# The two-choice expert feed-forward rebuilt: raw transposed rows against centred weights, inner columns on partitions, scores made in the tail of the stage ahead

**Profiler page.** The page is one execution under the profiler, slowest core; times in us unless marked ns, Lnnn a source line. Parts: engine busy times, 40 slices in busy tenths (PEclk is TensorE's granted clock), DMA queues, the critical chain, the costliest instruction groups (busy, mean ns, idle before and its releaser), DMA issues. The chain is left out here.

```text
span 1893.2 us, 27972 instructions
## 1 busy us (share of the span) xinstructions
PE 1501.6 (79%) x9134; PEld 815.3 (43%) x9134; DVE 1083.7 (57%) x2375; ACT 938.9 (50%) x2167; POOL 372.6 (20%) x538
## 2 busy tenths in 40 slices
PE   4895757999999495883899999994883958999768
PEld 4354643555555383872222222223773532222345
DVE  6575431333334526215988898957214758878466
ACT  3454334445444253223687878783222236777522
POOL 0230530000000171771311010000671001110000
PEclk7796777999999796996899999996896978999979
DMA  2002534020200455554121111003453023330000
GB/s 71 5 1 62 172 116 114 5 67 1 67 1 1 127 153 170 158 140 116 44 58 43 37 44 35 1 1 101 136 151 119 0 77 88 78 79 1 1 1 22
DMA packets 96046, 126.01 MB, mean 67 GB/s; under 512 B 14612, under 2 KB 65684, under 8 KB 95404
## 3 DMA queue, kind: packets, MB, share of 16 engines
q1 hardware_dynamic: 86252, 105.19, 19.5%
q0 software_dynamic: 7936, 16.27, 3.3%
q10 hardware_dynamic: 1728, 2.88, 0.8%
HBM read 87.49 MB, written 36.80 MB: 66 GB/s over the span
## 5 line engine op out<-in xcount | busy, mean ns | idle before, releaser
L2090 DVE TENSOR_REDUCE MAXI<-psum 128x2 f32<-128x1024 f32 x384 | 457.0, 1219 | 91.2 <-PE psum L1897 88.6
L2007 ACT ACTIVATE EX<-psum 128x512 f32<-128x512 f32 x768 | 412.6, 605 | 107.0 <-PE psum L1918 106.9
L1918 PE MATMUL psum<-QM,KM 64*128 64x512 bf16 x768 | 227.4, 383 | 32.4 <-ACT EX L2007 21.6
L2389 PE MATMUL psum<-EX,N 128*128 128x512 f32 x512 | 238.6, 609 | 0.0
L2451 ACT ACTIVATE EX<-psum 128x512 f32<-128x512 f32 x256 | 149.3, 599 | 174.1 <-PE psum L2381 174.1
L1897 PE MATMUL psum<-KM,QS 64*128 64x512 bf16 x768 | 184.3, 401 | 35.9 <-DMA QS<-parts 20.8
L1928 PE MATMUL psum<-EX,VST 128*32 128x512 f32 x1536 | 203.1, 604 | 1.0 <-ACT OT L2021 1.0
L1214 PE MATMUL psum<-m_XT,m_W 128*128 128x128 f32 x992 | 144.5, 292 | 30.1 <-DVE m_XT L1438 24.0
L1445 DVE TENSOR_SCALAR m_Y<-psum 128x128 f32<-128x128 f32 x124 | 36.1, 291 | 219.6 <-DMA y<-m_Y,m_ROWS 141.6
L2500 DVE COPY OT<-psum 128x512 f32<-128x512 f32 x64 | 44.3, 692 | 187.1 <-PE psum L2389 187.1
L1918 PEld LDWEIGHTS psum<-QM,KM 64*128 64x128 bf16 x768 | 56.6, 94 | 217.5 <-ACT EX L2007 155.8
(11 more groups left out here) (319 smaller groups left out, 2129.3 us busy)
## 6 DMA issues: line engine op xcount, KB each, us to landing
m_W<-in_w_dram SPq DMA_DIRECT2D x124, 256.0 KB
parts<-PART SPq DMA_DIRECT2D x36, 256.0 KB, 2.4
m_DOWN<-in_w_dram SPq DMA_DIRECT2D x32, 256.0 KB, 4.6
parts<-PART SPq DMA_DIRECT2D x12, 384.0 KB, 2.6
parts<-PART SPq DMA_DIRECT2D x36, 128.0 KB, 2.1
rows<-N SPq DMA_DIRECT2D x16, 256.0 KB, 3.2
N<-y SPq DMA_DIRECT2D x16, 256.0 KB, 4.3
QS<-parts SPq DMA_DIRECT2D x32, 128.0 KB, 3.8
```

The costliest lines, as they stand in the source:

```text
L1918: pe.matmul(bank_of(("score", n, i)), KM[r, buf, g, m, kt * P:(kt + 1) * P], QM[r, n % 2, MAPS[at] // slots, :], start=True, stop=True).th ...
L2007: act.activation(EX[:, n % 2, kt, MAPS[j], :], bank_of(("score", n, i)), ACT.Exp, scale=SM_SCALE).then_inc(S["exp"].sem, 1)
L2090: dve.tensor_reduce(MAXI[:, n % 2, qt, columns], pair(i), AX, ALU.max, negate=True).then_inc(S["reduced"].sem, 1)
L2389: last = pe.matmul(banks[4 + j], N[:, n // per_b * TB + kt, :], EX[:, n % 2, kt, j, :], start=kt == 0, stop=kt == TB - 1)
```

**Starting point.**

| what | us |
|---|---|
| median of 3 runs (lowest, highest) | 1893.79 (1889.36, 1898.24) |
| the profiled execution / its span | 1894.98 / 1893.2 |
| share of the span: PE, DVE, ACT busy | 79%, 57%, 50% |
| first of the two stages: moments done / scores read / first scale / moments of the next stage done | 1448.0 / 1461.7 / 1472.0 / 1534.8 |
| last stage: moments done / scores read / first scale / last hidden values | 1805.2 / 1817.7 / 1828.3 / 1883.2 |
| issue of the final store / end of the span | 1888.9 / 1893.2 |

**Task.**

```python
def _L3_ffn_ref(x, gate_w, w1, w2, w3):
    TOP_K = 2
    ...
    logits = xf @ gate_w
    scores = jax.nn.softmax(logits, axis=-1)
    top_scores, top_idx = jax.lax.top_k(scores, TOP_K)
    scale = jnp.zeros((T, E), dtype=x.dtype).at[jnp.arange(T)[:, None], top_idx].set(top_scores)
    xs = scale.T[:, :, None] * xf[None, :, :]
    h = jax.nn.silu(jnp.einsum('etd,edh->eth', xs, w1)) * jnp.einsum('etd,edh->eth', xs, w3)
    y = jnp.einsum('eth,ehd->etd', h, w2)
    out = y.sum(axis=0)
    return out.reshape(B, S, D)
...
    x = x + 0.5 * _L3_ffn_ref(_layernorm(x, axis=-1), ...)
    x = x + _L3_attn_ref(_layernorm(x, axis=-1), ...)
    x = x + 0.5 * _L3_ffn_ref(_layernorm(x, axis=-1), ...)
```

**Change tried.**

- The sixteen tiles of raw X are turned, and scored against router weights from which the mean over the channels is taken, at the end of the stage ahead (score_ahead and take_ahead, which the other routed stages already use). The row normalisation of this stage goes; the reciprocal root is multiplied into the scores and into the choice weights.
- w1 and w3 are centred once, in the first of the two stages, by a matmul each; they are loaded during the second attention.
- The projection now has the weights stationary: for each batch and each of four groups of 128 inner columns, inner columns lie on partitions and 512 tokens on the free axis. No turn of the hidden values and no copy of nT remain. The choice weights, now needed along the free axis, are split into three bf16 parts, turned by bf16 matmuls (columns), copied (CT), spread over 128 partitions by one bf16 matmul per unit (expand), and copied by ScalarE to SBUF (CX).
- VectorE scales unit u+1 before it finishes the hidden values of unit u; the residual is added once a batch; in the first stage the next stage's moments are partly taken between units.
- The last stage stores X batch by batch; the final store block goes.
- The loops over tiles on the device become straight code.

The diff, cut to its core (of the rewritten ffn3 only the new side is shown; its old side is in the listing above):

```diff
-        routed = {3: 1, 5: 1, 6: 2, 8: 2}
+        routed = {3: 1, 5: 1, 6: 2, 8: 2, 9: 3, 11: 3}
...
-        k.store()
+        if upto - 1 not in (9, 11):
+            k.store()
...
+    def load_f3(self, sp):
+        rload = self.semaphore_of("f3_weights")
+        for dst, name in ((self.f3w, "f3w"), (self.f3d, "f3d"), (self.f3sel, "f3sel")):
+            sp.dma_start(dst[:], self.a[name]).then_inc(rload.sem, 16)
+        self.f3asked = True
+
+    def store_batch(self, sp, b):
+        t = slice(b * TB, (b + 1) * TB)
+        sp.dma_start(self.out[:, t, :], self.X[:, t, :]).then_inc(self.semaphore_of("stored").sem, 16)
...
-    def route(self, weights, counted, loaded, sync, FIX):
...
@@ -1521,176 +1454,268 @@
...
+        asked = self.f3asked
+        kept = self.f3kept
+        self.f3kept = True
         stage = ExitStack()
+        PARTS = self.scratch("f3parts", [P, NT, 3, E], BF16, stage)
+        LEFT = self.scratch("f3left", [P, 2, NT, E], F32, stage)
+        CT = self.scratch("f3ct", [3 * E, NT * P], BF16, stage)
+        SELB = self.scratch("f3selb", [3 * E, IT * P], BF16, stage)
+        CX = self.scratch("f3cx", [P, 2, L], F32, stage)
+        z = self.scratch("f3z", [P, 2, 2, L], F32, stage)
+        th = self.scratch("f3t", [P, 2, L], F32, stage)
+        hT = self.scratch("f3hT", [P, 2, IT, L], F32, stage)
+        if not kept:
+            FIX = self.scratch("f3fix", [P, 2, L], BF16, stage)
+        S = {n: self.semaphore_of(f"f3_{n}") for n in "cols ct parts expand z tanh h".split()}
+        S |= {n: self.semaphore_of(f"moe_{n}") for n in ("spread", "constants")}
+        S |= {"proj": self.semaphore_of("moe_up"), "out": self.semaphore_of("moe_down"), "x": self.semaphore_of("gla_x")}
+        S |= {n: self.semaphore_of(f"route_{n}") for n in ("step", "shifted", "powered")}
+        stored = self.semaphore_of("stored")
+        U = B * IT
+        BANK_OF = (0, 1, 3, 2)
+        counts = {}
         with nc.Block() as block:
+            @block.sync
+            def _(sp):
+                if not asked:
+                    self.load_f3(sp)
+                if not kept:
+                    self.store_fixed(sp, 3, FIX)
+                if self.last:
+                    for b in range(B):
+                        sp.wait_ge(S["x"].sem, S["x"].at(b + 1))
+                        self.store_batch(sp, b)
+                    sp.wait_ge(stored.sem, stored.at(16 * B))
             @block.gpsimd
             def _(pool):
+                pool.wait_ge(weights.sem, 48)
+                pool.tensor_copy(SELB[:], self.f3sel[:]).then_inc(S["constants"].sem, 1)
+                if not kept:
+                    self.fill_fixed(pool, FIX)
             @block.tensor
             def _(pe):
+                def project(u):
+                    b, it = divmod(u, IT)
+                    if u >= 2:
+                        pe.wait_ge(S["z"].sem, S["z"].at(u - 1))
                     for s in range(2):
+                        last = pe.matmul(banks[4 + 2 * (u % 2) + s], self.f3w[:, s, it * P:(it + 1) * P],
+                                         nT[:, b * L:(b + 1) * L], start=True, stop=True)
                     last.then_inc(S["proj"].sem, 1)
+                def columns(b):
+                    for j in range(TB):
+                        last = pe.matmul(banks[BANK_OF[b]][0:3 * E, j * P:(j + 1) * P],
+                                         PARTS[:, b * TB + j].rearrange("p k e -> p (k e)"), self.identb[:],
+                                         start=True, stop=True)
+                    last.then_inc(S["cols"].sem, 1)
+                def expand(u):
+                    b, it = divmod(u, IT)
+                    if u < 2:
+                        pe.wait_ge(S["ct"].sem, S["ct"].at(u + 1))
+                    elif it == 0:
+                        pe.wait_ge(S["ct"].sem, S["ct"].at(b + 1))
+                    if u >= 2:
+                        pe.wait_ge(S["spread"].sem, S["spread"].at(u - 1))
+                    pe.matmul(banks[u % 2], SELB[:, it * P:(it + 1) * P], CT[:, b * L:(b + 1) * L],
+                              start=True, stop=True).then_inc(S["expand"].sem, 1)
+                def down(b, t):
+                    out = banks[2 + (b + 1) % 2]
+                    if t == 0:
+                        pe.wait_ge(S["h"].sem, S["h"].at(IT * (b + 1)))
+                        if b == 0:
+                            pe.wait_ge(S["ct"].sem, S["ct"].at(B))
+                        if b >= 2:
+                            pe.wait_ge(S["x"].sem, S["x"].at(b - 1))
                     for it in range(IT):
+                        last = pe.matmul(out[:, t * P:(t + 1) * P], hT[:, b % 2, it, t * P:(t + 1) * P],
+                                         self.f3d[:, it, :], start=(it == 0), stop=(it == IT - 1))
                     last.then_inc(S["out"].sem, 1)
+                if not kept:
+                    pe.wait_ge(weights.sem, 48)
+                    for s in range(2):
+                        pe.matmul(banks[6 + s], self.CENTRE[:], self.f3w[:, s, :], start=True, stop=True
+                                  ).then_inc(centre.sem, 1)
+                    pe.wait_ge(centre.sem, centre.at(4))
+                for u in range(2):
+                    project(u)
+                pe.wait_ge(S["parts"].sem, S["parts"].at(1))
+                pe.wait_ge(S["constants"].sem, S["constants"].at(1))
+                for b in range(B):
+                    columns(b)
+                for u in range(2):
+                    expand(u)
+                for u in range(U):
+                    if u + 2 < U:
+                        project(u + 2)
+                        expand(u + 2)
+                    if u >= IT:
+                        down(u // IT - 1, u % IT)
+                for t in range(TB):
+                    down(B - 1, t)
             @block.scalar
             def _(act):
+                self.norm_root(act)
+                act.preload_act_table(ACT.Exp)
+                if not kept:
+                    for s in range(2):
+                        act.wait_ge(centre.sem, centre.at(2))
+                        act.activation(self.f3w[:, s, :], banks[6 + s], ACT.Copy).then_inc(centre.sem, 1)
+                act.wait_ge(S["shifted"].sem, S["shifted"].at(1))
+                act.activation(rt[:, 1], rt[:, 0], ACT.Exp).then_inc(S["powered"].sem, 1)
                 act.preload_act_table(ACT.Tanh)
+                def take(b):
+                    act.wait_ge(S["cols"].sem, S["cols"].at(b + 1))
+                    act.activation(CT[:, b * L:(b + 1) * L], banks[BANK_OF[b]][0:3 * E, :], ACT.Copy
+                                   ).then_inc(S["ct"].sem, 1)
+                def spread(u):
+                    act.wait_ge(S["expand"].sem, S["expand"].at(u + 1))
+                    if u >= 2:
+                        act.wait_ge(S["z"].sem, S["z"].at(u - 1))
+                    act.activation(CX[:, u % 2, :], banks[u % 2], ACT.Copy).then_inc(S["spread"].sem, 1)
+                take(0)
+                take(1)
+                spread(0)
+                take(2)
+                take(3)
+                spread(1)
+                for u in range(U):
+                    act.wait_ge(S["z"].sem, S["z"].at(u + 1))
+                    if u >= 2:
+                        act.wait_ge(S["h"].sem, S["h"].at(u - 1))
+                    act.activation(th[:, u % 2, :], z[:, u % 2, 0, :], ACT.Tanh, scale=0.5).then_inc(S["tanh"].sem, 1)
+                    if u + 2 < U:
+                        spread(u + 2)
                 act.preload_act_table(ACT.Sqrt)
             @block.vector
             def _(dve):
+                ch = Chain(dve, S["step"])
+                s3 = [P, NT, E]
+                v, e, best, tie, logits, second, chosen, rest = (rt[:, k] for k in range(8))
+                def over(col):
+                    return col.unsqueeze(2).broadcast_to(s3)
+                def choose(into):
+                    ch.link(dve.tensor_reduce(best[:, :, 1], tie, AX, ALU.max))
+                    ch.link(dve.tensor_tensor(into, tie, over(best[:, :, 1]), ALU.is_equal))
+                def preferred(values, at_most):
+                    ch.link(dve.tensor_tensor(tie, values, over(at_most), ALU.is_equal))
+                    ch.link(dve.tensor_tensor(tie, tie, self.prefer[:].unsqueeze(1).broadcast_to(s3), ALU.mult))
+                def routed():
+                    N_ = self.norm
+                    dve.wait_ge(N_["root"].sem, N_["root"].at(1))
+                    dve.reciprocal(rs[:, 2, :], rs[:, 1, :]).then_inc(N_["variance"].sem, 1)
+                    dve.wait_ge(N_["variance"].sem, N_["variance"].at(1))
+                    scored = self.ahead["scored"]
+                    dve.wait_ge(scored.sem, scored.at(B))
+                    ch.link(dve.tensor_tensor(logits, banks[2][:, 0:NT * E].rearrange("p (t e) -> p t e", e=E),
+                                              over(rs[:, 2, :]), ALU.mult))
```

(152 more changed lines are left out.)

51 lines of the change are left out of this document (14 added, 37 removed).

**Effect.** The kernel now needs 1.6% less time.

The changed kernel takes 1864.7 us (median of 3, 1863.82 to 1865.1) against 1893.79 us before; the ratio is 0.9841, 95% interval 0.9827 to 0.9856. The profiled execution's span is 1862.0 us against 1893.2, and nearly all of that lies in the two rebuilt stages and the tail ahead of the first.

The account below looks back on a forecast made before the run. VectorE paced the loop before; TensorE was to bind it after, 46 us against 55.6. From 1893.8 us, less 14 (head), 16 (loops) and 2 (end), plus 1 (centring): about 1862 us, 8 times in 10 between 1849 and 1876.

Parts of the forecast that it names:

- TensorE: Loop: without the turns but with a short bf16 matmul more, 2.9 us a unit instead of 3.2; it now binds.
- The loop's time: Both stages: tanh hidden, one residual a batch instead of four; 46 us against 55.6, saving 8 us a stage, 16 in all.
- 2.7 was forecast: Loop: VectorE estimated at 2.7 us a unit, against 3.5 us a tile before.
- Head: Scores end some 4 us after the last moments instead of 12.5; saves 8 us in last stage, 6 in first.
- Choice: Between scores and first scale: five small operations and bf16 splitting more, but projections run beneath it; level.
- The centring of the weights: First stage, under the choice: costs about 1 us exposed.
- End: After the last sum only the last quarter of the store remains; saves 2 us.
- The rival, TensorE at half clock through the loop: Unit 5.8 us, stage 93 us instead of 55.6, kernel near 1950 us; chance of slower by over 0.5%: 0.02.
- half clock in the first units: Start of the loop: TensorE at half clock gives back 2 us of the loop's gain, leaving 8 us a stage.
- a forecast of 31 us: Whole kernel: savings of 14 (head), 16 (loops) and 2 (end), less 1 for centring.

**Why the prediction was right in the time, and where its steps missed.**

The prediction was 1862 us (1849 to 1876); measured were 1864.7, ratio 0.9841 (0.9827 to 0.9856). In the traces the two rebuilt stages and the tail ahead of them gained 30.0 us. The stretches below are: the tail of the expert stage ahead of the first rebuilt stage, the head (from the last moments to the scores read), the choice (to the first scaling by the choice weights), the loop (from there to the last hidden values; 16 units or tiles) and the end.

**The main cause of the outcome** is the loops: 16.5 of the 30.0 us, and there it is VectorE's new order, which alone brought 13.3 us in the old layout. The kernel before left VectorE idle for every tanh, 11.1 us in the last stage; the changed one scales the next unit in that time, and the wait reads 0.0. Two runs show it from both sides. In the kernel before, with its layout kept, scaling the next tile first and nothing else brought the loops from 55.0 and 54.9 to 47.5 and 49.1 us and the kernel from 1893.45 to 1875.82 us. The changed kernel with the tanh wait put back has loops of 52.7 and 53.2 us instead of 46.6 and 46.8, and takes 1877.59 us. The new layout without the order is thus worth 2.3 and 1.7 us in the loops, and on top of the order 0.9 and 2.3 us. Over the whole kernel the order is worth 17.6 us given to the kernel before and 12.9 us taken from the changed one; all the rest of the change is worth 11.2 to 15.9 us, most of it ahead of the loops.

**TensorE: right that it comes to bind, but only for half of the loop, and wrong in what the layout gives it.** The prediction took TensorE from 3.2 us (42.3 of 47 us busy at 3.5 us a tile make 3.15) to 2.9 us a unit, since the turns of the hidden values go and only a short bf16 matmul comes, which spreads the choice weights over the partitions. Measured are 3.13 us a unit in the changed kernel and 3.11 a tile in the old layout with the new order: 0.49 us of turns went, 0.31 of spreading came, and the projections and the w2 product beside it grew from 1.72 to 1.82 and from 0.90 to 1.00 us. The step's estimate was built on busy times, and these mislead where matmuls overlap: the turns read 0.66 us busy in the trace, but the next group starts 0.49 us after them.

**The loop's time was met in part by luck.** Sixteen units at the forecast 2.9 us make 46 us, from which half clock was to take back 2 us of the gain; sixteen at the measured 3.13 would make 50.1. The last stage's loop took 46.8 us from start to start, 47.5 with the last operation, because TensorE's unit doesn't count sixteen times in it. The first two units are projected beneath the choice, the first four have no w2 product beside them, and the last four w2 products lie behind the loop. While TensorE lives on that lead, VectorE sets the pace, at 2.75 us a unit (2.7 was forecast) for seven of them, and 3.12 us a unit holds only for the last six. The unit was set too short and counted too often, and the two errors cancelled.

**Head: its 14 us came out by two errors that cancelled, and a cost was missing.** Scores were to be ready 4 us after the last moments, as TensorE would have half of its work left at half clock. Half was left: it worked for 5.2 us past the last moments at granted clock 0.50, of the 10.2 us that turns and scores took at the same clock when they were made within the stage. But half of 10.2 is more than 4, and 0.8 us more go by until the scores are read. So it was 6.1 us in both stages, against 12.6 in the last stage and 13.7 in the first before: 6.5 and 7.6 us saved where 8 and 6 were forecast, 14.1 together. Not foreseen was that the same work makes the expert tail ahead of the first stage longer, 16.1 us instead of 12.7. ScalarE takes its work in program order, and a copy of turned columns stands between two weighings; it waits for TensorE's turns, so the next batch is weighed late, and VectorE waited 3.2 us for that. With the copies put behind all weighings the tail took 12.5 us and the waits were gone. The head's gain less the tail's loss was 10.7 us instead of 14. The Trainium skill, page "TensorE: Matmul & The Clock Gate", section "Architectural detail: the array is 16× 32×32, not 1× 128×128", says that ScalarE's and VectorE's queues are strictly first in, first out; the 3.2 us agree with it.

That the place of the scores, not the missing row normalisation, makes most of the head's gain is shown by the changed kernel with the scores made at the start of the stages: 10.8 us from the moments to the scores instead of 6.1, and 1874.34 us. In the first stage 3.2 of these 4.8 us are lost again in the tail, and 1.0 us of the rest is a wait for the router's weights that the kernel before had there.

**Choice: about level, as forecast.** From the scores to the first scale the last stage went from 10.6 to 9.6 us and the first from 10.3 to 10.0. The 24 small operations instead of 18, the five of the bf16 splitting among them, are paid by projections that now run beneath them. The centring of the weights, forecast at 1 us exposed, shows as 0.4 us, the first stage's 10.0 against the last one's 9.6; no run took the centring out alone.

**End: 2 us, as forecast.** From the last sum to the end of the span are 2.6 us with one quarter of X left to store, against 4.6 us for the whole of X. No run changed the store alone, so this rests on the marks.

**The rival, TensorE at half clock through the loop, did not occur.** The granted clock was 1.00 from 1820 to 1850 us. The forecast that half clock in the first units gives back 2 us a stage was too high: in the last stage the first two projections of the loop came after 1.60 us of idleness and ran at 0.64 and 0.77 of the clock, and the third unit was scaled 5.59 us after the first, against 4.37 in the first stage, where the clock was 1.00. That is 1.2 us in one stage and nothing in the other.

Idle time on TensorE cost more in the last product with w2, the same 32 records each time. It took 3.84 us at granted clock 1.00 after 1.84 us of idleness (last stage of the changed kernel), 5.39 us at 0.69 after 2.88 us (its first stage), and 6.79 us at 0.54 after 3.56 us (last stage with the tanh wait put back). The 3.0 us between the first and the last are part of the order's worth. The same page of the Trainium skill, section "What's actually happening", says that "the default state is throttled, and activity releases the throttle"; the trace agrees, with 0.54 after the longest of these pauses and 1.00 while TensorE was busy from 1820 to 1850.

So the total was met by terms that erred in opposite directions: against a forecast of 31 us the head with its tail gave 3.3 us less and the ends 0.4 less (2.0 in the last stage, while the first one's end grew by 0.4); the choice with the centring gave 2.2 more and the loops 0.5 more, which makes the 30.0.

**What to carry to other kernels.**

Look first for an engine that waits for a helper inside its own program order, and give it the next unit's independent work before the dependent half of this one: that single move, without any new layout, brought 17.6 of the 29 us here (15.0 by the marks in the two stages). When work is moved into the tail of another stage, look at the in-order queue of every engine that it passes through; a copy put between two weighings cost 3.2 us on a third engine. Before a layout is changed to spare an engine, take its need for one unit from the start of one instruction group to the start of the next in a steady stretch, not from busy sums. Then count how many units that engine really has inside the stretch: work done ahead of it and behind it made 46.8 us of what would have been 50.1.

**What was unexpected in the hardware.**

- A short bf16 matmul between f32 matmuls costs more than itself. Spreading took 0.31 us from its start to the next group's, and the groups before and after it took 0.1 us longer each than in the all-f32 loop of the old layout with the new order. In the trace its weight load starts at 1843.46, with the matmul at 1843.47, while in the projection ahead of it the loads run beside the matmuls (two from 1841.54, one each at 1842.09 and 1842.52, under matmuls that run on from 1841.65 to 1843.53). That the type is what stops the early load is an inference; no run varied it.
- The same last product of 32 records took 3.84 us at granted clock 1.00 and 6.79 us at 0.54, with a pause of 1.84 us in the one case and 3.56 us in the other ahead of it. A third case lies between them, 5.39 us at 0.69 after 2.88 us. In the loops ahead of the first and the last case the clock was 1.00, from 1820 to 1850 and from 1830 to 1864 us.
